# Decoder layer on one core: the first loads in order of use with a wait of their own each, and the maxima of the expert weights and the scores' bias one step later

## The diff under test

The five first loads are taken apart. Order of issue: x of row 0, the norm's weights, qkv weights and bias, x of row 1, output bias, context of row 0, the other weights, mask, context of row 1, two pieces. The one semaphore becomes several: ScalarE waits for the norm's weights, TensorE and VectorE for qkv weights and bias ahead of the first projection and of the first use of the bias, GpSimd for the output bias ahead of the first `x2b`. VectorE's wait for GpSimd's constants moves to the same place. ScalarE runs an exponential of one column at the start, so that its function table is loaded, and VectorE's start waits for that; the column it reads (`minus_half`) is GpSimd's first memset now.

The maxima lie in all 14 slots of steps 1 and 2 and in eight of step 3, none in step 0. The mask's slot is the first of step 1. Own maxima, exchange and scales follow the last maximum at the same distances, so they come one slot earlier.

```diff
-        MAX_AT = [(0, p) for p in range(1, 2 * SLOTS)] + [(i, p) for i in (1, 2) for p in range(1, 2 * SLOTS, 2)]
-        MAX_AT += [(3, p) for p in range(MAX_PIECES - len(MAX_AT))]
+        MAX_AT = [(i, p) for i in (1, 2, 3) for p in range(2 * SLOTS)][:MAX_PIECES]
-        MASK_AT = (0, 7)
+        MASK_AT = (1, 0)
...
-        FIRST_LOADS = [(lnw, ln_w), (lnb, ln_b), (w_qkv, qkv_wT), (b_qkv, qkv_b.partition_broadcast(P)),
-                       (b_out, out_b.partition_broadcast(P))]
-        LATER_LOADS = [(w_out, out_wT), (w_q2, WqT), (w_k2, WkT), (w_v2, WvT), (w_o2, WoT), (w_gate, gate_wT), (b1_max, b1T)]
+        NORM_LOADS = [(lnw, ln_w), (lnb, ln_b)]
+        QKV_LOADS = [(w_qkv, qkv_wT), (b_qkv, qkv_b.partition_broadcast(P))]
+        LATER_LOADS = [(w_out, out_wT), (w_k2, WkT), (w_v2, WvT), (w_q2, WqT), (w_o2, WoT), (w_gate, gate_wT), (b1_max, b1T)]
...
             load_x(0, 0)
+            for to, of in NORM_LOADS:
+                sp.dma_start(to[:], of).then_inc(norms_in, 16)
+            for to, of in QKV_LOADS:
+                sp.dma_start(to[:], of).then_inc(qkv_in, 16)
             load_x(1, 1)
-            for to, of in FIRST_LOADS:
-                sp.dma_start(to[:], of).then_inc(first_in, 16)
+            sp.dma_start(b_out[:, :], out_b.partition_broadcast(P)).then_inc(bias_in, 16)
+            load_c(0, 0)
             for to, of in LATER_LOADS:
                 sp.dma_start(to[:], of).then_inc(later_in, 16)
             sp.dma_start(mask_i, mask.partition_broadcast(P)).then_inc(mask_in, 16)
-            load_c(0, 0)
             load_c(1, 1)
...
         def _(pool):
+            pool.memset(minus_half[:, :], -0.5).then_inc(minus_half_set, 1)
...
-            pool.wait_ge(first_in, 16 * len(FIRST_LOADS))
...
                 elif what == "self twice":
+                    if not again and s == 0:
+                        pool.wait_ge(bias_in, 16)
                     pool.wait_ge(x_loaded[s], 16 * i + 16)
...
         def _(act):
-            act.wait_ge(first_in, 16 * len(FIRST_LOADS))
+            act.wait_ge(minus_half_set, 1)
+            act.activation(own_max[:, 0:1], minus_half[:, :], ACT.Exp).then_inc(table_in, 1)
+            act.wait_ge(norms_in, 16 * len(NORM_LOADS))
...
         def _(dve):
-            dve.wait_ge(first_in, 16 * len(FIRST_LOADS))
-            dve.wait_ge(pool_consts, 1)
+            dve.wait_ge(table_in, 1)
...
                 elif stage == "qkv":
+                    if not again and s == 0:
+                        dve.wait_ge(qkv_in, 16 * len(QKV_LOADS))
+                        dve.wait_ge(pool_consts, 1)
                     dve.wait_ge(qkv_ps, r + 1)
...
         def _(pe):
-            pe.wait_ge(first_in, 16 * len(FIRST_LOADS))
             pe.wait_ge(pool_consts, 1)
...
                 elif stage == "qkv":
+                    if not again and s == 0:
+                        pe.wait_ge(qkv_in, 16 * len(QKV_LOADS))
                     pe.wait_ge(hT_ready, r + 1)
```

More of the change, by code:

```diff
@@ L262, in two_sems @@
             return [sem(f"{name}{s}") for s in range(2)]
-        first_in, later_in = sem("first_in"), sem("later_in")
+        norms_in, qkv_in, bias_in, later_in = map(sem, ("norms_in", "qkv_in", "bias_in", "later_in"))
+        minus_half_set, table_in = sem("minus_half_set"), sem("table_in")
         mask_in, bias_set = sem("mask_in"), sem("bias_set")
@@ L666, in _ @@
             pool.memset(chunk_heads[:, :], 1.0)
-            pool.memset(minus_half[:, :], -0.5)
             pool.memset(ones[:, :], 1.0)
```

## The computation

```python
def attn(x):                       # self-attention, weights ln, qkv, out
    h = (x - mu) / sqrt(var + 1e-5) * ln_w + ln_b
    q, k, v = split_heads(h @ qkv_w.T + qkv_b)
    q, k = q / max(norm(q), 1e-12), k / max(norm(k), 1e-12)
    p = softmax(q @ k.T * 16 ** 0.5)
    return x + merge_heads(p @ v) @ out_w.T + out_b

def xattn(x, c, mask):             # Q from x, K and V from c
    scores = where(causal & (mask != 0), Q @ K.T / 16 ** 0.5, -inf)
    return merge_heads(softmax(scores) @ V) @ Wo.T

def ffn(x):
    w, e = top_2(softmax(x @ gate_w.T))
    w = w / sum(w)
    out = sum(w_j * (gelu(x @ W1[e_j] + b1[e_j]) @ W2[e_j] + b2[e_j]) for j in (0, 1))
    return out + gelu(x @ sW1 + sb1) @ sW2 + sb2

x = layernorm(x + attn(x))
x = layernorm(x + xattn(x, ctx, mask))
x = layernorm(x + ffn(x))
```

## Baseline

| | |
|---|---|
| median of the runs | 1499.53 us (1497.42 to 1501.13) |
| profiled execution | 1504.57 us |
| its span, first to last instruction | 1502.8 us |
| busy, share of the span | PE 86%, DVE 68%, PEld 65%, ACT 46%, POOL 32% |
| mean granted clock of TensorE | 0.94 |

### One profiled run, no edit

How to read it: one execution, slowest core, us unless ns; L and a number is a source line. 1 busy time by engine, 2 the same in 40 slices (tenths; PEclk the granted TensorE clock), 3 DMA queues, 4 the chain that set the end, 5 groups by cost and what they waited for, 6 DMA issues and landing times.

```text
span 1502.8 us, 31849 instructions
## 1 busy us (share of the span) xinstructions
PE 1299.1 (86%) x10688; PEld 975.9 (65%) x10689; DVE 1020.8 (68%) x2123; ACT 690.3 (46%) x1570; POOL 483.2 (32%) x467
## 2 busy tenths in 40 slices
PE   1379899999999999999857986999999999999760
PEld 0145556666666666666525875899998898998650
DVE  3668878888888888887437553666666666665766
ACT  0135456666666666666423332444444444443332
POOL 1234434443444443444004663111111211111222
PEclk9589999999999999999858998999999999999985
DMA  7333524433334433341029872111111111110347
GB/s 252 116 98 104 152 85 127 130 121 101 100 118 129 126 112 121 106 130 36 8 79 338 270 250 89 49 50 43 49 44 46 40 46 49 46 44 26 116 150 236
DMA packets 105217, 162.75 MB, mean 108 GB/s; under 512 B 10301, under 2 KB 84542, under 8 KB 104896
## 3 DMA queue, kind: packets, MB, share of 16 engines
q1 hardware_dynamic: 98336, 145.05, 31.0%
q0 software_dynamic: 6816, 16.86, 2.9%
HBM read 102.47 MB, written 61.23 MB: 109 GB/s over the span
## 4 chain that ended last, share of the span: by engine, by line
PE 43%; issue 22%; POOLq 9%; DVE 8%; DMA 8%; POOL 7%; DVEq 2%; ACT 1%; SPq 1%; ACTq 0%
PE up_psum L1596 15%; PE down_psum L1603 15%; POOLq L711 7%; PE ps_cross L1423 3%; DMA x_ring<-x_dram 3%; DMA w_piece<-W 2%; POOL rstd L696 2%; PE ps_self L1423 2%; DMA xs_dram<-x_ring,row_of 2%; POOL xs_dram L774 1%; PE xT_psum L1580 1%; PE ps_cross L1450 1%; DMA xs<-x_dram 1%; POOL qk_rn L703 1%; DVE minus_max L1060 1%
## 5 line engine op out<-in xcount | busy, mean ns | idle before, releaser
L925 ACT ACTIVATE hid<-up_psum,b_now,unscale 128x256 f32<-128x256 f32 x440 | 224.2, 560 | 361.6 <-PE up_psum L1596 321.2
L1603 PE MATMUL down_psum<-w,hid_parts 128*128 x1872 | 255.3, 273 | 0.0
L1596 PE MATMUL up_psum<-xsT,w 128*128 128x256 f16 x1872 | 255.3, 273 | 0.0
L703 POOL TENSOR_TENSOR qk_rn<-qk_ss,minus_half 128x32 f32<-128x32 f32 x32 | 173.8, 5431 | 194.5 <-DVE qk_ss L1029 194.5
L786 POOL DMA_INDIRECT y_dram<-ys,row_of x78 | 77.8, 998 | 377.6 <-DVE ys L1350 374.6
L1603 PEld LDWEIGHTS down_psum<-w,hid_parts 128*128 128x128 f16 x1872 | 183.2, 98 | 21.2
L1596 PEld LDWEIGHTS up_psum<-xsT,w 128*128 x1872 | 183.2, 98 | 20.7
L1315 DVE TENSOR_SCALAR hid_parts<-hid,scale 128x512 f16<-128x512 f32 x220 | 108.9, 495 | 126.6 <-ACT hid L925 126.4
L1317 DVE SCALAR_TENSOR_TENSOR hid_parts<-hid,scale,hid_parts 128x512 f16<-128x512 f32 x220 | 167.6, 762 | 16.6
L860 ACT ACTIVATE S<-ps_cross,minus_max 128x128 f32<-128x128 f32 x512 | 138.8, 386 | 21.3 <-DVE minus_max L1060 21.2
L696 POOL TENSOR_TENSOR rstd<-mv,minus_half 128x1 f32<-128x1 f32 x96 | 54.6, 569 | 273.4 <-DVE mv L982 273.4
(11 more groups left out here) (187 smaller groups left out, 2111.8 us busy)
## 6 DMA issues: line engine op xcount, KB each, us to landing
w_piece<-W SPq DMA_DIRECT2D x36, 512.0 KB, 3.8
w_piece<-W SPq DMA_DIRECT2D x48, 384.0 KB, 3.9
w_parts<-w_split SPq DMA_DIRECT2D x48, 384.0 KB, 3.3
w<-w_parts SPq DMA_DIRECT2D x16, 1024.0 KB, 10.9
xs_dram<-empty SPq DMA_DIRECT2D x12, 903.0 KB, 5.6
xs<-xs_dram SPq DMA_DIRECT2D x39, 258.0 KB, 2.7
y_in<-y_dram SPq DMA_DIRECT2D x16, 512.0 KB, 6.4
x_in<-x SPq DMA_DIRECT2D x32, 128.0 KB, 2.1
```

What stands on the lines that cost most here:

```text
L703: pool.tensor_tensor(qk_rn[s][:, :], qk_ss[s][:, :], minus_half[:, :].broadcast_to([P, 2 * HEADS]), ALU.pow).then_inc(units_ready, 1)
L925: a = act.activation(hid[b % 2][:, at, :], up_psum[:, b, at * ROWS_OF:(at + 1) * ROWS_OF], ACT.Gelu, bias=b1_now[par][:, m:m + 1], scale=u ...
L1596: t = pe.matmul(up_psum[:, b, at:at + ROWS_OF], w1_of(e, a, c, m), xsT[par][:, x, c, :], start=(k == 0), stop=(k == len(products) - 1))
L1603: d = pe.matmul(down_psum[t][:, 0:DIM], hid_parts[par][:, h, m, t * P:(t + 1) * P], w2_of(e, a, m), start=(m == 0 and k == 0), stop=(m == ...
```

## Measured

The kernel now needs 1.7% less time.

The changed kernel takes 1474.28 us (median of 4 runs, 1472.15 to 1478.96), the kernel before 1498.47 beside it (4 runs, 1497.14 to 1501.13): ratio 0.9833, 95% interval 0.981 to 0.9856. A second comparison, five runs of the changed kernel and nine of the one before, gave 1473.97 and 1499.87: 0.9823 (0.9801 to 0.9845). The forecast was 1471.9, with a range of 1464 to 1482. The profiled execution takes 1474.38, its span 1472.6.

A forecast was written before the change was run, and what follows sets the result against it. First attention rows stand behind work not needed before the fourth step. Terms -33.6 + 2.8 + 2.7 + 2.2 + 1.9 - 3.6 = -27.6 us: profiled 1504.57 to 1477.0, less 5.04 to the median, 1471.9; range 1464 to 1482.

The forecast's parts named there:

- start of H2: The front, up to VectorE's statistics of row 2: at 24.9 instead of 58.52, -33.6 us.
- H2: Attention half-step from row 2's statistics to row 3's: gets mask and seven maxima, 28.8 against 26.01, +2.8 us.
- H3: Half-step from row 3's statistics to row 4's: three more maxima, seven in all, length taken as 23.8, +2.7 us.
- H4 and H5: Half-steps of rows 4 and 5: four and three more maxima, each length taken as 23.8, +2.2 and +1.9 us.
- H6: Half-step from row 6's statistics to row 7's: seven maxima before and after, 23.22, no change.
- H7: Half-step from row 7's statistics to row 8's: one maximum fewer, TensorE's 2.93 gap gone, 22.7 against 26.29, -3.6 us.
- start of H8: Row 8's statistics, from where both kernels issue the same: sum of all terms, -27.6 us from 198.61.
- cold H3: Rival: TensorE's clock low in H3, projection 2.6, scores 1.0, transposes 0.3 longer; sum -23.7, 1475.8 us; chance 0.20.
- the late projection: Rival: first projection held for the pieces' loads, 11.6 later; -16.0, 1483.5 us; chance 0.08 together with nothing covered.
- the loads as bound: Rival: each piece waits for its load alone, 5.0 us a piece, H8 at 228.4; 1529.3 us; chance 0.02.
- All covered: Rival: VectorE's idle time hides the added maxima, H3 to H5 as long as before; -34.4, 1465.1 us; chance 0.11.
- nothing covered: Rival: no added work hidden, H2 +11.8, H3 to H5 +12.0; -13.4, 1486.1 us; chance 0.08 with the late projection.

The follow-up runs named there:

- The first two experiments: Number 1 and number 2: the two parts of the change, each alone, 1499.3 and 1475.45 us.
- experiments 3 and 4: Changed kernel with the mask in another slot: third, back in the first slot of H1, 1490.61 us; fourth, in the first slot of H3, 1475.25 us.
- number 2: Changed kernel's new maxima and mask slots, with the loads and the one wait of the kernel before: 1475.45 us, ratio 0.9847 to the kernel before.
- Number 1: Changed kernel's new loads and waits, with the maxima and mask slots of the kernel before: 1499.3 us against 1499.4, ratio 1.0001.
- the added matmuls: Changed kernel plus eight matmuls in H2 whose results nobody reads: 1468.55 us; with three maxima moved into H1 as well, 1468.87 and, run again, 1470.26.
- numbers 7 and 10: Seventh: changed kernel with first two pieces loaded earlier and three maxima in H1, 1471.16 us. Tenth: number 2 run again, 1475.78 us.

## Afterwards

### Why the prediction came out as it did

The gain lies where the prediction put it, in the start of H2, and the time is in the range. That the sum at H8 is only 0.4 off (-27.2 for -27.6) is in part luck: its terms missed by +0.7, -1.6, +1.2, -1.0, -0.6 and +1.7, which nearly cancel. These are the terms beside both profiles of the changed kernel, each against the one profile of before:

| term | predicted | first | second |
|---|---|---|---|
| start of H2 | -33.6 | -32.9 | -33.3 |
| H2 | +2.8 | +1.2 | +1.1 |
| H3 | +2.7 | +3.9 | +3.8 |
| H4 | +2.2 | +1.2 | +0.8 |
| H5 | +1.9 | +1.3 | +1.3 |
| H6 | 0 | 0 | 0 |
| H7 | -3.6 | -1.9 | -3.4 |
| start of H8 | -27.6 | -27.2 | -29.8 |

- *The front* held, and so did its cause: the bias b_qkv does end last for the projection (at 8.5, said 8.1). The projection took 4.64, not 4.25, which is most of the 0.7. The first two experiments show the reason behind the term: the tables make it, the loads' order only adds to it.
- *H2* was sized 1.6 too long. VectorE took row 1's projection at 37.06 (I said 37.1) although H2 started 0.7 later, which makes H2 0.7 shorter; and from there to the end went 15.8, not 13.95 + 2.7. The mask was covered as argued (experiments 3 and 4).
- *H3 was the step that failed:* I forecast it warm, with a granted clock of 1.00, and gave the cold H3 0.20. It was cold, 0.86, with scores of 2.08 as that rival says; 4.26 for the projection, not its 5.49, since the clock rose while it ran (0.50 from 57.1 to 59.1, 1.00 from 60.1). Warm, the same seven maxima cost 0.9 to 1.3 (21.98 to 22.32 in the five warm profiles, 21.06 before), not 2.7: I charged the maxima too much and the clock nothing, and the two errors cancel in part, which leaves 1.2. The 24.99 is just under the 25 that I named as a sign of being wrong.
- *H4 and H5* had the same error in the price of a maximum: H4's four cost 0.8 to 1.2 (said 2.2), H5's three 1.3 (said 1.9). Going through H4's queue by hand gave 23.8; H6's own 23.22 was the better ceiling.
- *H7* was right about the gap: there is none of 2.93 any more, and H7 is 22.85 (said 22.7) in the second profile and between 22.84 and 22.85 in numbers 2, 3 and 4, which have the same tables of maxima and scales. But the term was priced from the one profile of before, 26.29. Number 1, with the old tables, has the same gap, and behind it scores at the upper level:

```profile
193.93 1.13 PE L1458 MATMUL ps_self<-q_diag,kT 64*128 64x512 f32 x4 [2.92 <-DVE q_diag L1005]
```

Its H7 is 24.54. So of the 3.4 between 26.29 and 22.85 the tables brought 1.7 (24.54 to 22.85), and 1.75 lie in the clock of that one profile; and the 2.08 that the prediction put down to 2.93 of idle time does not follow from the idle time alone. The first profile of the changed kernel ran level with the second up to the units and lost its 1.5 behind them, where the three matmuls shown took 4.87 in place of 3.19.
- *From H8 to the end* I took a constant. It is not one: in the thirteen profiles here it lies between 1298.8 and 1304.2. Before, the first matmul behind the routing stood at 790.42, after at 758.24 and 758.90, 32.2 and 31.5 earlier; at the routed rows (925.75, 895.23, 895.71) 30.5 and 30.0 remain.
- *The time* also carried over the 5.04 by which the profile of before lies over the median shown with it, while the changed kernel's two profiles lie 0.10 and 0.71 over theirs. So the profiled execution came out 2.6 below the 1477.0 of the sum and the median 2.4 above the 1471.9, nearer to the 1475.8 of a cold H3; the runs gained 24.2 and 25.9, not 27.6.
- Of the signs, the statistics (3.08), H2 and H3 (25.61, 52.84), H8 (171.39) and the mask's place came as named; the clock of H3 and its idle time on loads (1.98, said under 1.5; 1.51 of it while VectorE's next input, the projection, was still to come) did not.
- Of the rivals, the late projection and the loads as bound are out (8.55; in H4 to H6 VectorE waits for no load). All covered is out as well, though nearer than nothing covered.

### What to carry to other kernels

When a load is moved forward, look at what stands in the queue of the engine that uses it. Here earlier loads were worth nothing until the maxima that wait for something else were moved out of the way, and 6.5 to 7.1 us at the start of H2 afterwards. Deferred work was free only beside an engine that ended later still, as the mask in H2, and its price is read best from a step that already carries the full load, as H6 did. When work is moved off the front, look at TensorE's clock in the step after the gap, price it as a term of its own, and do not take a term from a single profile in which the clock had fallen.

### What was not expected of the hardware

- TensorE's clock differs between executions of one schedule: number 2's kernel gave an H3 of 25.07 in one profile and 22.32 in the next, on another chip; the changed kernel's H7 took 24.35 and 22.85, and behind the same gap of 2.9 the scores took 2.08 before and 1.13 in number 1. H3 was at 1.00 in all three profiles with the added matmuls (22.02, 22.06, 22.20), and of the seven others with seven maxima and no mask in H3 in two (numbers 7 and 10), at 0.75 to 0.86 in five. The added matmuls seem to make it sure, but three of three against two of seven does not prove that, and what tips it without them is not settled.
- In H1 of number 3 a mask of 6.85 us made the half-step 13.1 longer; about half of that was its load, which landed only at 19.38.
- The same 64 indirect transfers lasted 113 to 117 us from the first's start to the last's end over the thirteen profiles, though their code is the same in all.
